# One language-model layer on one core: the second MLP product from f16 halves, and VectorE's order of work around it

### Which function is being tuned?

```
x = irfft(mixed modes) + residual
x = layernorm(x, ln1_g, ln1_b)
h = gelu(x @ mlp_w1 + mlp_b1)              # 256 -> 1024
x = x + h @ mlp_w2 + mlp_b2                # 1024 -> 256
x = layernorm(x, ln2_g, ln2_b)
q, k, v, gates, ... = projections of _layernorm(x); q, k, v through a conv of 4 taps and silu
```

### What does the change do?

The second MLP product takes both operands as a high and a low f16 half, in three products per block (high x high, high x low, low x high), accumulated over the hidden blocks k with the blocks of tokens inside. ScalarE makes the high half of each hidden block after its gelu, VectorE the low half; `hid` becomes a ring of four blocks. `w2` is loaded once more in the embedding stage, where its largest magnitude is taken together with those of the other weights, and split in the first turn of the layers. The norm's output is scaled and shifted by GpSimd alone, with the two rows of bias summed ahead, and the product's scale is undone in the sum behind it. VectorE's conv pieces stand at other places of its turn, the residual rows are loaded one turn in advance, and in the list of ScalarE the load stands elsewhere; in VectorE's list `split_xn` stands behind five conv pieces of the turn in place of three, with two of the six in the turn before.

```
@@ embed_and_transform @@
+                sp.dma_start(w1_scaled.rearrange("p (c n) -> p c n", c=HK), d["w2"].rearrange("(c p) n -> p c n", p=P)).then_inc(w2_seen, 16)
...
-                    if k == 6:
+                    if k == 3:
+                        dve.wait_ge(w2_seen, 16)
+                        take_max(2, ALU.min, halves.mins, w1_scaled)
+                    elif k == 4:
+                        nc.vector.tensor_reduce(halves.maxes[:, 2:3], w1_scaled, AX.X, ALU.max).then_inc(w2_measured, 1)
+                    elif k == 7:
...
@@ layers, GpSimd @@
-                def shift_x3(i, slot):
-                    pool.wait_ge(rows_loaded, 32)
+                def scale_x3(i, slot):
+                    if isinstance(i, int) and i == 0:
+                        pool.wait_ge(rows_loaded, 32)
+                        nc.gpsimd.tensor_tensor(rows[:, 1], rows[:, 1], rows[:, 2], ALU.add).then_inc(biases_summed, 1)
+                        pool.wait_ge(biases_summed, 1)
+                    pool.wait_ge(normed[0], done(i))
+                    pool.wait_ge(x4_ready, done(i - SLOTS))
+                    nc.gpsimd.tensor_tensor(x3b[:, slot], x2[:], row(0), ALU.mult).then_inc(x3_scaled, 1)
                     pool.wait_ge(x3_scaled, done(i))
-                    nc.gpsimd.tensor_tensor(x3[:, slot], x3[:, slot], row(1), ALU.add).then_inc(x3_ready, 1)
-
-                def shift_x3_again(i, slot):
-                    pool.wait_ge(x3_ready, done(i))
-                    pool.wait_ge(x4_ready, done(i - SLOTS))
-                    nc.gpsimd.tensor_tensor(x3b[:, slot], x3[:, slot], row(2), ALU.add).then_inc(x3b_ready, 1)
+                    nc.gpsimd.tensor_tensor(x3b[:, slot], x3b[:, slot], row(1), ALU.add).then_inc(x3b_ready, 1)
...
@@ layers, VectorE @@
                 def front_scale(i, slot):
                     low_half((x2_high, x2_turned, x2_split), i, slot, x2[:], x2_halves)
 
-                    dve.wait_ge(rows_loaded, 32)
-                    dve.wait_ge(normed[0], done(i))
-                    dve.wait_ge(x3b_ready, done(i - SLOTS))
-                    nc.vector.tensor_tensor(x3[:, slot], x2[:], row(0), ALU.mult).then_inc(x3_scaled, 1)
...
+                        last = nc.vector.scalar_tensor_tensor(out=x4[:, js].rearrange("p c n -> p (c n)"), in0=p_y[bb][:, :],
+                                                              scalar=hid_cols[:, 1:2], in1=x3b[:, slot, js].rearrange("p c n -> p (c n)"),
+                                                              op0=ALU.mult, op1=ALU.add)
...
+                def low_hidden(i, numbers):
+
+                    for k in numbers:
+                        dve.wait_ge(hid_high, done(i * HK + k))
+                        nc.vector.scalar_tensor_tensor(out=hid_halves[:, 1, k], in0=hid[:, k % RING], scalar=hid_cols[:, 0:1],
+                                                       in1=hid_halves[:, 0, k], op0=ALU.mult, op1=ALU.subtract).then_inc(hid_split, 1)
+
+                def low_front(i, slot):
+                    low_hidden(i, range(HK // 2))
+
+                def low_rear(i, slot):
+                    low_hidden(i, range(HK // 2, HK))
...
-                turns(dve, [(copy_modes_turned, 0), (third_stats, 2), (front, 0), (convolve_first, 3), (split_xn, 2),
-                            (convolve_rest, 3), (after_mlp, 1), (front_scale, 0), (scale_h, 1)], NP, own=own)
+                turns(dve, [(copy_modes_turned, 0), (convolve_third, 3), (third_stats, 2), (front, 0), (low_front, 1), (convolve_fourth, 3),
+                            (low_rear, 1), (convolve_fifth, 3), (split_xn, 2), (convolve_sixth, 3), (after_mlp, 1), (front_scale, 0),
+                            (convolve_two, 2), (scale_h, 1)], NP, own=own)
...
@@ layers, ScalarE @@
+                def high_hidden(i, k):
+
+                    act.wait_ge(gelu_done, done(i * HK + k))
+                    nc.scalar.activation(hid_halves[:, 0, k], hid[:, k % RING], ACT.Copy, scale=hid_cols[:, 0:1]).then_inc(hid_high, 1)
+
                 def mlp(i, slot):
 
                     act.wait_ge(down_done, done(i - 1))
                     for k in range(HK):
                         act.wait_ge(up_done, done(i * HK + k))
-                        nc.scalar.activation(hid[:, k], p_h[k % 2][:, :], ACT.Gelu, bias=bias_up[:, k:k + 1], scale=up_scale)\
+                        act.wait_ge(hid_split, done(i * HK + k - RING))
+                        nc.scalar.activation(hid[:, k % RING], p_h[k % 2][:, :], ACT.Gelu, bias=bias_up[:, k:k + 1], scale=up_scale)\
                             .then_inc(gelu_done, 1)
+                        if k > 0:
+                            high_hidden(i, k - 1)
+                    high_hidden(i, HK - 1)
...
-                turns(act, [(load_residual, 0), (mlp, 1), (last_norm, 2), (first_norm, 0), (activate, 3),
-                            (project_first, 2), (second_norm, 1), (project_rest, 2), (take_gates, 2)], NP)
+                turns(act, [(mlp, 1), (last_norm, 2), (first_norm, 0), (activate, 3), (load_residual, -1),
+                            (project_first, 2), (second_norm, 1), (project_rest, 2), (take_gates, 2)], NP, own=own)
...
@@ layers, TensorE @@
                 def mlp_down(i, blocks):
-                    for j in blocks:
-                        for k in range(HK):
-                            if j == 0:
-                                pe.wait_ge(gelu_done, done(i * HK + k))
-                            last = nc.tensor.matmul(p_y[j // 2][:, (j % 2) * D:(j % 2 + 1) * D], hid[:, k, j * P:(j + 1) * P],
-                                                    w2[:, k], start=(k == 0), stop=(k == HK - 1))
+                    for k in range(HK):
+                        pe.wait_ge(hid_split, done(i * HK + k))
+                        for j in blocks:
+                            for m, (of_w, of_x) in enumerate(HALVES):
+                                last = nc.tensor.matmul(p_y[j // 2][:, (j % 2) * D:(j % 2 + 1) * D], hid_halves[:, of_x, k, j * P:(j + 1) * P],
+                                                        w2[:, of_w, k], start=(k + m == 0), stop=(k == HK - 1 and m == 2))
                     return last
...
-                    mlp_down(i, range(NT // 2))
+                    mlp_down(i, range(0, NT, 2))
...
-                    mlp_down(i, range(NT // 2, NT)).then_inc(down_done, 1)
+                    mlp_down(i, range(1, NT, 2)).then_inc(down_done, 1)
```

More of the change, by code:

```diff
@@ L109, in __init__ @@
         self.bias_up = s.sb("bias_up", [P, HK])
-        self.scale_cols = s.sb("scale_cols", [P, 4, 2])
+        self.scale_cols, self.hid_cols = s.sb("scale_cols", [P, 4, 4]), s.sb("hid_cols", [P, 4])
         self.ident, self.idft, self.half = s.sb("ident", [P, P]), s.sb("idft", [P, dims["T"]]), s.sb("half", [P, 2 * dims["T"] // P])
-        self.maxes, self.mins = s.sb("maxes", [P, 2]), s.sb("mins", [P, 2])
-        self.all_max, self.diag, self.ones = s.sb("all_max", [2, 1]), s.sb("diag", [2, 2]), s.sb("ones", [2, P])
+        self.maxes, self.mins = s.sb("maxes", [P, 4]), s.sb("mins", [P, 4])
+        self.all_max, self.diag, self.ones = s.sb("all_max", [4, 1]), s.sb("diag", [4, 4]), s.sb("ones", [4, P])
         whole = mixed_sb[:].rearrange("p h b r m -> p (h b r m)")
@@ L138 @@
 ROW_SCALE, WEIGHT_MAX = 1024.0, 16384.0
+HID_MAX, RING = 32768.0, 4
 class Constants:
@@ L369, in prepare @@
                         take_max(1, ALU.min, halves.mins, wp_whole)
+                    elif k == 14:
+                        dve.wait_ge(bias_done, 1)
+                        prepared(nc.vector.tensor_tensor(halves.bias_up[:], p_bias[:, 0:HK], cols[:, 0:HK], ALU.add))
+                        take_max(3, ALU.min, halves.mins, halves.bias_up[:])
+                        take_max(3, ALU.max, halves.maxes, halves.bias_up[:])
                     elif k == 15:
@@ L375, in prepare @@
                         dve.wait_ge(max_turned, 1)
-                        prepared(nc.vector.tensor_reduce(halves.all_max[:], p_max[0:2, 0:P], AX.X, ALU.max))
-                        nc.vector.tensor_scalar(halves.diag[:], ident[0:2, 0:2], halves.all_max[:], None, ALU.mult).then_inc(diag_ready, 1)
+                        prepared(nc.vector.tensor_reduce(halves.all_max[:], p_max[0:4, 0:P], AX.X, ALU.max))
+                        nc.vector.tensor_scalar(halves.diag[:], ident[0:4, 0:4], halves.all_max[:], None, ALU.mult).then_inc(diag_ready, 1)
                     elif k == 21:
                         dve.wait_ge(max_spread, 1)
-                        prepared(nc.vector.tensor_scalar(scale_cols[:, 0], p_max[:, P:P + 2], 1e-30, None, ALU.max))
+                        prepared(nc.vector.tensor_scalar(scale_cols[:, 0], p_max[:, P:P + 4], 1e-30, None, ALU.max))
                         prepared(nc.vector.reciprocal(scale_cols[:, 1], scale_cols[:, 0]))
@@ L384, in prepare @@
                             .then_inc(scales_known, 1)
-                        dve.wait_ge(bias_done, 1)
```

(86 more changed lines are left out.)

6 lines of the change are left out of this document (3 added, 3 removed).

### Where does the old version spend its time?

One profiled execution on the slowest core, in us unless ns is written; L12 is line 12 of the kernel. 1 busy time (PEld: TensorE's weight loads), 2 busy tenths in 40 slices (PEclk: granted clock), 3 DMA queues, 4 the chain that ended last, 5 costly groups with the idle time before them and its releaser, 6 DMA issues. The chain is left out here.

```text
span 3739.3 us, 60134 instructions
## 1 busy us (share of the span) xinstructions
PE 3487.3 (93%) x14567; PEld 2208.7 (59%) x14567; DVE 3234.4 (86%) x4421; ACT 2036.7 (54%) x4217; POOL 2483.3 (66%) x2918
## 2 busy tenths in 40 slices
PE   6879999999999997399999999999999999999698
PEld 5755656566665654255555555555555555565586
DVE  7845877777777777799999999999999999999698
ACT  3315767676767675444454555545455454445574
POOL 6704444444445453688888888888888888777564
PEclk9989999999999999799999999999999999999899
DMA  5523555555555465410110111101111111100894
GB/s 153 173 58 70 118 105 118 106 121 106 122 103 125 101 127 115 114 34 17 45 34 23 44 34 37 42 20 48 34 34 34 29 46 37 31 0 0 277 304 162
DMA packets 783109, 308.61 MB, mean 83 GB/s; under 512 B 680753, under 2 KB 721202, under 8 KB 783026
## 3 DMA queue, kind: packets, MB, share of 16 engines
q1 hardware_dynamic: 753426, 284.81, 31.1%
q10 hardware_dynamic: 25504, 18.68, 1.6%
q0 software_dynamic: 4096, 4.20, 0.6%
HBM read 137.74 MB, written 136.31 MB: 73 GB/s over the span
## 5 line engine op out<-in xcount | busy, mean ns | idle before, releaser
L1529 ACT ACTIVATE scan_S<-scan_S,mixed_modes 128x256 f32<-128x256 f32 x2040 | 785.2, 448 | 841.3 <-DVE scan_Sq L1616 530.4
L1789 PE MATMUL scan_S<-scan_uk,scan_ident 128*128 128x512 f32 x2048 | 1022.2, 615 | 52.0 <-ACT scan_S L1529 34.7
L1801 PEld LDWEIGHTS scan_p_o<-scan_Sq,scan_ident 128*128 128x128 f32 x4064 | 772.4, 190 | 321.1 <-issue 242.5
L1801 PE MATMUL scan_p_o<-scan_Sq,scan_ident 128*128 128x256 f32 x4064 | 960.0, 379 | 0.0
L1610 DVE TENSOR_REDUCE scan_r<-scan_Sk 128x64 f32<-128x1024 f32 x510 | 624.4, 1224 | 17.5
L1789 PEld LDWEIGHTS scan_S<-scan_uk,scan_ident 128*128 128x128 f32 x2048 | 344.1, 189 | 468.5 <-POOL scan_uk L1398 355.7
L1616 DVE TENSOR_TENSOR scan_Sq<-scan_S,scan_q 128x1024 f32<-128x1024 f32 x510 | 618.5, 1213 | 0.0
L1398 POOL TENSOR_TENSOR scan_uk<-scan_u,scan_k 128x512 f32<-128x512 f32 x512 | 552.8, 1101 | 36.7 <-POOL scan_u L1384 29.8
L1398 POOL TENSOR_TENSOR scan_uk<-scan_u,mixed_modes 128x512 f32<-128x512 f32 x508 | 548.5, 1101 | 38.5 <-POOL scan_u L1384 36.2
L739 POOL TENSOR_SCALAR lay_vare<-lay_mv 128x4 f32<-128x4 f32 x96 | 48.4, 504 | 616.4 <-DVE lay_mv L822 612.1
L1074 PE MATMUL lay_p_y<-lay_w,lay_hid 128*128 128x256 f32 x2048 | 447.4, 379 | 0.0
(11 more groups left out here) (230 smaller groups left out, 4593.6 us busy)
## 6 DMA issues: line engine op xcount, KB each, us to landing
scratch_qkv<-lay_conv_out SPq DMA_DIRECT2D x378, 128.0 KB, 3.4
scratch_residual<-emb_x SPq DMA_DIRECT2D x64, 256.0 KB, 2.0
lay_res<-scratch_residual ACTq DMA_DIRECT2D x32, 512.0 KB, 4.5
scratch_hidden<-lay_h_out SPq DMA_DIRECT2D x32, 512.0 KB, 2.7
scratch_gate<-lay_gate SPq DMA_DIRECT2D x32, 512.0 KB, 3.8
scan_v<-scratch_qkv SPq DMA_DIRECT2D x64, 256.0 KB, 3.7
scan_q<-scratch_qkv SPq DMA_DIRECT2D x64, 256.0 KB, 2.7
fin_o<-scratch_o SPq DMA_DIRECT2D x64, 256.0 KB, 4.5
```

The costliest lines, as they stand in the source:

```text
L1529: last = nc.scalar.activation(S[x][:, g], S[x][:, g], ACT.Copy, scale=alpha[:, x * GC + g, bass.ds(n, 1)])
L1789: last = nc.tensor.matmul(S[x][:, bank * 2:bank * 2 + 2].rearrange("p g e d -> p (g e d)"), ident[:], uk[x][:, bank * 2:bank * 2 + 2].rear ...
L1801: last = nc.tensor.matmul(p_o[slot][:, 0:2 * G * DH], ident[:], Sq[:, slot, e].rearrange("p t g d -> p (t g d)"), start=(e == 0), stop=(e ...
```

### What were the times without the change?

| | before |
|---|---|
| median of 3 runs | 3739.42 us (3738.57 to 3742.75) |
| the profiled execution: its own time | 3741.11 us |
| its span | 3739.3 us |
| PE (matmul) busy | 3487.3 us, 93% |
| DVE (VectorE) busy | 3234.4 us, 86% |
| ACT (ScalarE) busy | 2036.7 us, 54% |
| POOL (GpSimd) busy | 2483.3 us, 66% |
| mean granted TensorE clock | 0.978 |

### Faster or slower?

The kernel now needs 10.6% more time.

The changed kernel takes 4137.36 us (median of 4 runs, 4134.57 to 4143.43) beside 3741.09 us for the kernel before on the same chip: 1.1062 times as long, 95% interval 1.1049 to 1.1075. The profiled execution has a span of 4137.2 us, 398 us more than before. Nearly all of it lies in the layers. VectorE copies the turned modes once in each of the 32 turns; from the first to the last of these copies there are 1147.4 us before and 1522.6 us after, so the mean turn went from 37.0 to 49.1 us (divided by 31) and the 31 turns took 375 us more. The first copy comes 4.1 us later than before, and from the last copy to the start of the scan there are 17 us more. The scan and the last stage take the same within 2 us.

The account below looks back on a forecast made before the run. The prediction took TensorE to bound the layers, with a turn of 35.2 us: 31 turns x 2.0 = 62 us less, and about 6 us more for measuring and splitting w2. 3739 - 62 + 6 = 3683 us, range 3635 to 3735.

Parts of the forecast that it names:

- the set-up: Ahead of the layers: measuring and splitting w2 was estimated to cost about 6 us.
- TensorE's own price: Second MLP product: 96 f16 matmuls of 256 columns at 10.6 to 12.1 us a turn, replacing 14.0 us.
- The spread conv pieces ... take some away again: VectorE's order: moved conv pieces and the earlier residual load win back some in-order waiting; no size given.
- about 32.4 us: VectorE's busy time a turn: 28.4 us plus eight low halves, less one 1217 ns scaling given to GpSimd.
- The turn as the largest busy time plus a little: Layers: turn taken as 35.2 us, with TensorE at 33.8 to 35.3 us and in-order waits costing something.
- The other side: Layers: TensorE waits behind VectorE's order over 3 us a turn; turn 38.2 us, about 3776 us; slower 0.12.

### Why was the prediction wrong?

The forecast was 3683 us, 62 us less from shorter turns and 6 us more for the set-up; measured were 4137.36 us, 396 us more than before. The main cause is VectorE's new order of the conv pieces. Put into the kernel before with the float32 product left alone, that order made it 240 us slower. In the changed kernel, moving one conv piece away from GpSimd's row operations and issuing the conv stores ahead of one DMA turn (a DMA that transposes the halves of x2) gave back 331 of the 396 us.

- **TensorE's own price was right.** The 96 f16 matmuls were forecast at 10.6 to 12.1 us a turn in place of 14.0; they take 10.7. The set-up, forecast at 6 us, showed as a start of the layers 4.1 us later.
- **"The spread conv pieces ... take some away again": the step that failed, with the wrong sign.** The forecast let the conv pieces at their new places in VectorE's order win time back. An empty place in the order was taken as free, and what runs beside it on GpSimd, and what the moved piece itself waits for, was not asked. The third piece landed beside four row operations of GpSimd and took 10.7 us for 2.8. With that piece alone moved the kernel took 4003.14 us, 134 us less, and the conv operations were back at 0.75 us. The first piece was moved to a time at which the store of its output's previous contents had not been issued, and waited 6.3 us a turn. With the stores alone issued earlier the kernel took 3952.71 us, 185 us less. With both edits it took 3806.62 us. That is 97 us less than with the conv pieces in the old order (3903.30 us, with the stores where the change has them), so spread pieces can win time back where they meet neither loss.
- **VectorE at "about 32.4 us" a turn: undersized.** In the changed kernel it was 40.9. Of the 8.5 us missed, 7.9 are the stretched piece (10.7 less 2.8), and most of the rest the eight low halves, at 0.74 us each where 0.61 to 0.68 was forecast. With both edits, where the stretched piece is gone, VectorE had 33.7 us of a mean turn of 38.9; the low halves, which now meet GpSimd's last row operation, took 0.88 us each there.
- **The turn as the largest busy time plus a little: the wrong model.** The forecast of 35.2 us took the larger of the two engines' busy times and next to nothing for order. A turn is a loop: TensorE's second product, VectorE's sum and statistics, the conv pieces put there, `scale_h` and the copy of the modes, TensorE's inverse transform and first product, and the second product again. In the changed kernel one turn reads, from the trace: 4.5 us of VectorE behind the product, 6.3 of waiting for the store, 5.8 for two conv pieces, 1.6 for scaling and copy, 0.2 to TensorE, 2.0 for the inverse transform, 20.3 for the first product with its wait for the low halves, 10.65 for the second: 51.3 us, the whole turn. In the kernel with both edits, leaving out some of the conv work outside this loop gained nothing (12 us more), while leaving out as much inside it took 46 us off.
- **The f16 product is a loss too, without the new order.** With VectorE's conv pieces in the old order and everything else of the change the kernel took 3903.30 us, 162 us more than before. Here TensorE waited 5.0 us a turn for the DMA turn of xn, whose split stands behind the new low halves in VectorE's order. The forecast had only a gain for the product.
- **The other side was named and far too small.** TensorE waiting behind VectorE's order was given as the way to a slower kernel, with a turn of 38.2 us, 3776 us and a chance of 0.12. TensorE did wait behind VectorE's order, 5.2 us for the copy of the modes and 4.9 us for gelu behind the low halves in one turn of the layers, but for the stretched piece and the stores more than for the handover of hidden blocks that was named; the mean turn was 49.1 us.

What stays open: the last 65 us of the f16 product with both edits. The loop carries part of them, as the 46 us show; TensorE's waits for the two DMA turns (1.9 and 1.0 us a turn with that conv work left out) may carry some of the rest, which was not taken apart. What the half clock of TensorE costs by itself was not tried either. From the matmuls of one turn of the changed kernel it is, as an estimate, 3.4 us a turn on the loop: 2.08 us for 1.14 in the inverse transform and 5.26 for 2.75 in the last twelve matmuls of the first product. It follows the waits, so it is part of what the two edits gave back. The earlier load of the residual was not run alone; in the kernel before, the wait that it takes away was 19.0 us in 800 us of layers.

### What carries over to other kernels?

Before work is moved into a wait of an engine, look at what the other engines do in that stretch: a wait can be the quiet place that a neighbour's operations need, and the moved work brings its own waits (here for a store in another queue). When several engines stand near the turn's length, look for a loop of handovers that is longer than any engine's busy time: walk it once in the timeline and add it up. Here it came to 51.3 us where VectorE's busy time was 40.9. Two changes that can be built apart should be priced apart: here each of them lost without the other, 240 and 162 us.

### What did the runs show of the hardware?

Beside GpSimd's row operations of 2.34 to 2.80 us, VectorE's conv operations took 2.45 to 2.73 us each, for 0.49 and 0.75 us alone, one of them to each GpSimd operation; GpSimd's took up to 2.80 us for the 2.35 of the kernel before. The statistics of the norms, with one input, took 1.40 us for four beside such a row operation, as elsewhere. The Trainium skill, SBUF — State Buffer, section "Who interferes with whom", states that a VectorE instruction with two SBUF inputs contends with a GpSimd instruction that reads SBUF, and that one with at most one SBUF input outside the 2-port modes does not. With that statement of the Trainium skill the trace agrees, for the two-input conv operations (2.73 us for 0.75) and for the statistics (1.40 us either way). The first operation of a piece has one tensor input and was held too (2.45 us for 0.49); that section of the Trainium skill counts its kind, `tensor_scalar`, among those that can enter a 2-port mode, and in which mode it ran no run here shows.

After an idle time of 5.2 us TensorE's next matmuls ran at half speed, the lower of its two levels (1.2 and 2.4 GHz): from 1050 to 1052 us the granted clock is 0.50, and eight matmuls of the inverse transform took 2.08 us for 1.14. After 4.9 us of waiting it is 0.50 again from 1016 to 1021 us, and twelve matmuls of the first product took 5.26 us, where twelve of the same shape took 2.75 later in that turn. The granted clock was 0.86 to 0.88 in most windows of the layers, where it had been 1.00 before and was 1.00 again with both edits and two conv pieces cut inside the loop. So in that stretch of the trace each wait of TensorE of about 5 us was followed by work at half speed.
